# A 16-batch transformer kernel on one core: the first stage reordered, with matmuls of ones ahead of it

## The chip, the cores and the metric

The kernel runs on one NeuronCore of one Trainium2 chip. The time is device microseconds of one execution; the median of three runs counts. Before the change it is 1083.99 us (1082.79 to 1084.38).

## The reference

x has 16 batches of 512 tokens with 128 features, in float32. Two layers follow each other, each an attention-like part and a feed-forward part, all four with a layer norm before and the sum after.

```python
def _layernorm(x, axis=-1, eps=1e-05):
    m = jnp.mean(x, axis=axis, keepdims=True)
    v = jnp.var(x, axis=axis, keepdims=True)
    return (x - m) / jnp.sqrt(v + eps)

# layer 0, attention part (mixer)
B = x @ W2 + b2                                # 16 columns
C = x @ W3 + b3
delta = softplus(x @ W1 + b1)
y = x * delta * sum_n(B * C)                   # what the einsums come to
# layer 0, feed-forward part: weights replaced by their signs times a mean size
alpha = mean(abs(w), axis=1);  bw = w + (alpha * sign(w) - w)
out = gelu(x @ bw1.T + b1) @ bw2.T + b2        # 128 -> 512 -> 128
# layer 1: attention with running sums of K V, then 8 experts (128 -> 512 -> 512 -> 128), top 2 per token
x = x + mixer(norm(x)); x = x + ffn0(norm(x)); x = x + attn1(norm(x)); x = x + experts(norm(x))
```

## The kernel before, in words

A batch of 512 tokens is four blocks (T = 4) of 128 rows by 128 columns; all 16 batches stay in `xres` on the chip. The kernel has three stages, one after the other: the mixer and the first feed-forward part (0 to about 182 us), the attention with routing, and the experts. Only the first stage is changed. Each engine has its own program; they meet at semaphores. The order within an engine is written out by hand, and nothing overtakes.

The first stage is a software pipeline, `pipeline(engine, 4, 4, mixer_ffn)`: step i works on several batches at once. In step i

- VectorE finishes the mixer of batch i-2 (`mixer_y`, L1463 and L1466), normalises batch i for the mixer (`ln_apply` with v = 0, L456, which writes `xn`), takes statistics of batch i+1 (first norm) and of i-2 (second norm; L414, four instructions each), adds the bias to the projections of batch i-1 (`mixer_z`, L1447), multiplies and sums B and C, turns the statistics into mean and variance, adds the feed-forward result of batch i-4 to x (L1499), and normalises batch i-2 for the feed-forward part (`ln_apply` with v = 1, L456, which writes `xn2`, in the region buffer).
- GpSimd adds the mixer's result to x (L720) for batch i-2 and raises variances to the power -1/2 (`ln_power`, L449), once for either norm. Statistics of i-2 wait for L720.
- ScalarE applies gelu (L898, four per batch) for batch i-3, copies the transposed batch from PSUM (L866) and takes abs, exp and ln of batch i-1 (L908, L910, L912) for the softplus. It loads the table for exp and ln (L905) and that for gelu (L915) in each step.
- TensorE runs, in this order: `ffn_in` of batch i-3 (L1129, four products, eight instructions), the transposes of the first norm of batch i (L1086, from `xn`), a quarter of `ffn_out` of i-4 and half of that of i-3 (L1142, bias L1137), the mixer's projections of batch i (L1120), the transposes of the second norm of i-2 (L1086, from region), a quarter of `ffn_out`.

The moments come by hand out of the six numbers that bn_stats writes for a block (a count, a mean and a sum of squares for either half): `ln_halves` (L422, L423), `ln_means` (L431 to L433), `ln_variance` (L440), each behind a semaphore of the step before. `ln_apply` adds the negative mean and multiplies.

Ahead of the loop, and in its steps 0 and 1, the weights are set up. VectorE takes signs of the two feed-forward weights (`signs`, L1416 and L1420; negative signs in `bneg`), ScalarE sums the sizes (L872, L873), VectorE multiplies signs by sizes (`signed_scales`, L1426 to L1434, at the end of step 0) and adds the rest (`lay_out`, L1441, at the end of step 1). TensorE transposes weights in its own `lay_out` (L1093 to L1111), behind step 1. GpSimd writes constants first (L656 to L684), `ones_bf` among them; VectorE's first statistics wait for the end of the memsets, TensorE's first instruction for all constants. SP issues the loads; their order isn't touched.

Of the kernel before, what the change touches and what calls it, by code (L numbers as in the profile page):

```python
# [15 lines left out]
P = 128  # L16
# [23 lines left out]
def build(nc, x_in, W1, b1, W2, b2, W3, b3, fw1, fb1, fw2, fb2, Wq, Wk, Wv, Wc, Ltri,  # L40
# [26 lines left out]
    with ExitStack() as ctx:  # L67
# [39 lines left out]
        nalpha = sb("nalpha", [P, HC + 1])  # L107
# [3 lines left out]
        both = [sb(f"both{v}", [P, T, 2]) for v in range(2)]  # L111
        diff = [sb(f"diff{v}", [P, T]) for v in range(2)]
        diffsq = [sb(f"diffsq{v}", [P, T]) for v in range(2)]
        nmean = sb("nmean", [P, 2, T])
        var = sb("var", [P, 2, T])
# [78 lines left out]
        absjunk, at = carve(at, 2, H)  # L194

# [101 lines left out]
        consts = sem("consts")  # L297
        lmask = sem("lmask")
# [12 lines left out]
        ln_both = sem2("ln_both")  # L311
# [94 lines left out]
        SETUP_STEP = 1  # L406
        WLOADS = (2, 1, 2)
# [9 lines left out]
        def ln_halves(dve, *norms):  # L417


            for v, n in norms:  # L420
                dve.wait_ge(ln_stats[v], n + 1)
                dve.tensor_tensor(both[v][:, :, :], stats[v][:, :, 1:3], stats[v][:, :, 4:6], ALU.add)  # L422
                dve.tensor_tensor(diff[v][:, :], stats[v][:, :, 1], stats[v][:, :, 4], ALU.subtract)\  # L423
                    .then_inc(ln_both[v], 1)

        def ln_means(dve, *norms):

            for v, n in norms:
                dve.wait_ge(ln_both[v], n + 1)
                after(dve, ln_done[v], n)  # L430
                dve.tensor_scalar(nmean[:, v, :], both[v][:, :, 0], -0.5, None, ALU.mult)  # L431
                dve.tensor_scalar(var[:, v, :], both[v][:, :, 1], 1.0 / D, EPS, ALU.mult, ALU.add)
                dve.scalar_tensor_tensor(diffsq[v][:, :], diff[v][:, :], 0.25, diff[v][:, :], ALU.mult, ALU.mult)\  # L433
                    .then_inc(ln_moments[v], 1)

        def ln_variance(dve, *norms):

            for v, n in norms:
                dve.wait_ge(ln_moments[v], n + 1)
                dve.tensor_tensor(veps[:, v, :], var[:, v, :], diffsq[v][:, :], ALU.add).then_inc(ln_veps[v], 1)  # L440

        def ln_moments_of(dve, *norms):

            for step in (ln_halves, ln_means, ln_variance):
                step(dve, *norms)
# [28 lines left out]
        def experts(engine, expert):  # L474

            for e in range(NE):
                expert(e, e % 2)

# [384 lines left out]
        def _(act):  # L863
# [4 lines left out]
            def sums_of_sizes():  # L868
# [4 lines left out]
                act.activation(absjunk[:, 1, :], fw2raw, ACT.Abs, accum_out=absum[:, HC:HC + 1]).then_inc(abs_done, 1)  # L873

# [206 lines left out]
        def _(pe):  # L1081
# [7 lines left out]
            def lay_out():  # L1089
# [13 lines left out]
                pe.wait_ge(sign_done, 4)  # L1103
# [62 lines left out]

            pe.wait_ge(consts, 3)
# [241 lines left out]
        def _(dve):  # L1409
            fw = [fw1raw.rearrange("p c d -> p (c d)"), fw2raw]  # L1410

            def signs():

                dve.wait_ge(fload, 32)
                for w in range(2):
                    last = dve.tensor_scalar(bpos[:, w, :], fw[w], 0.0, None, ALU.is_gt)  # L1416
                last.then_inc(sign_done, 1)
                dve.wait_ge(sign_done, 1)
# [459 lines left out]
```

## Time and profile before

| | before |
|---|---|
| median of 3 runs | 1083.99 us |
| profiled execution | 1080.74 us, span 1078.9 us |
| TensorE busy | 1037.3 us (96%) |
| VectorE busy | 850.8 us (79%) |
| ScalarE busy | 558.2 us (52%) |
| GpSimd busy | 566.3 us (52%) |
| mean granted clock of TensorE | 0.992 |

The span runs from the first to the last instruction; the profiled execution's time is 1.84 us longer. Busy shares are means over three stages with different limits. In the first stage VectorE is busy 9 tenths or more in most slices (its row of the page begins 7999994), as TensorE is. In the views, PE is TensorE, PEld its weight loads, DVE VectorE, ACT ScalarE, POOL GpSimd.

### The profile page before, as it was taken

What the parts mean: (1) busy time and instruction counts of PE and PEld (TensorE: products, weight loads), DVE (VectorE), ACT (ScalarE), POOL (GpSimd) and SP (SyncE); (2) the same over time, 40 slices, a digit from 0 to 9 for tenths busy, and PEclk for the clock granted to TensorE, in tenths of its full rate; (3) what the DMA queues carried; (4) which work ended last, traced back from release to release, by engine and by line L of the source; (5) the groups of instructions that cost most, each with busy time, mean ns of one, the idle gap of its engine ahead of it and who ended that gap; (6) DMA issues with size and microseconds to landing.
All of it is one profiled execution on the core that took longest, in us unless ns stands there. A gap on an engine that the chain in (4) does not pass through costs nothing.

```text
span 1078.9 us, 25586 instructions
## 1 busy us (share of the span) xinstructions
PE 1037.3 (96%) x7495; PEld 901.1 (84%) x7495; DVE 850.8 (79%) x2758; ACT 558.2 (52%) x1271; POOL 566.3 (52%) x633
## 2 busy tenths in 40 slices
PE   5999999999999999889999999999999999999995
PEld 4677776566666666789999999999999999999994
DVE  7999994999999999867676676776776776776663
ACT  4888885455455454544354454544544544544442
POOL 5333333448888888755544445445445444444443
PEclk9999999999999999899999999999999999999998
DMA  5100000011111113233432324224333323322221
GB/s 159 43 1 0 0 0 1 10 33 40 56 53 40 55 51 100 74 100 78 89 51 51 79 46 89 46 41 94 51 50 74 52 50 75 52 30 31 31 30 15
DMA packets 76434, 54.43 MB, mean 50 GB/s; under 512 B 7924, under 2 KB 70600, under 8 KB 76360
## 3 DMA queue, kind: packets, MB, share of 16 engines
q0 software_dynamic: 26176, 26.89, 14.9%
q1 hardware_dynamic: 50184, 26.66, 9.0%
q8 instruction: 34, 0.56, 0.2%
q14 instruction: 40, 0.33, 0.1%
HBM read 26.90 MB, written 26.62 MB: 50 GB/s over the span
## 4 chain that ended last, share of the span: by engine, by line
PE 81%; DVE 8%; issue 3%; ACT 3%; POOL 2%; DMA 1%; DVEq 0%; POOLq 0%; SPq 0%; ACTq 0%
PE ps L1313 11%; PE ps L1315 11%; PE ps L1314 11%; PE ps L1225 9%; PE ps L1178 4%; PE ps L1129 4%; PE ps L1305 3%; PE ps L1338 3%; PE ps L1340 3%; PE ps L1339 3%; PE ps L1306 3%; PE ps L1307 3%; PE ps L1213 2%; PE ps L1142 2%; PE ps L1086 2%
## 5 line engine op out<-in xcount | busy, mean ns | idle before, releaser
L1313 PE MATMUL ps<-g1h,wh 128*128 128x256 f32 x1072 | 313.7, 293 | 2.5 <-ACT region L1027 2.0
L1315 PE MATMUL ps<-g1h,wl 128*128 128x256 f32 x1072 | 301.9, 282 | 0.0
L1314 PE MATMUL ps<-g1l,wh 128*128 128x256 f32 x1072 | 301.4, 281 | 0.0
L802 POOL DMA_INDIRECT out_dram<-region,ids_cur x132 | 210.4, 1594 | 147.5 <-DVE region L1737 108.8
L1313 PEld LDWEIGHTS ps<-g1h,wh 128*128 128x128 f32 x1072 | 201.7, 188 | 3.8 <-issue 2.1
L1314 PEld LDWEIGHTS ps<-g1l,wh 128*128 128x128 f32 x1072 | 202.3, 189 | 0.0
L1315 PEld LDWEIGHTS ps<-g1h,wl 128*128 128x128 f32 x1072 | 201.7, 188 | 0.0
L1032 ACT ACTIVATE region<-ps,ebias 128x256 f32<-128x256 f32 x67 | 31.9, 475 | 241.3 <-PE ps L1340 241.3
L747 POOL DMA_INDIRECT dispatched<-xrow,idx x128 | 130.2, 1017 | 49.5 <-issue 31.5
L1021 ACT ACTIVATE region<-ps,ebias 128x256 f32<-128x256 f32 x268 | 113.0, 475 | 68.3 <-PE ps L1307 68.0
L1225 PE MATMUL ps<-region,tri 128*128 128x512 f32 x256 | 122.0, 599 | 2.0 <-DVE region L1531 1.5
L1723 DVE TENSOR_TENSOR g2l<-region,g2h 128x256 fp32r<-128x256 f32 x268 | 115.4, 431 | 9.2
L1723 DVE TENSOR_TENSOR g1l<-region,g1h 128x256 fp32r<-128x256 f32 x268 | 114.0, 425 | 9.3
L1027 ACT ACTIVATE region<-ps,ebias 128x256 f32<-128x256 f32 x268 | 105.2, 474 | 14.6 <-PE ps L1315 13.9
L537 POOL TENSOR_TENSOR region<-region 128x1024 f32<-128x1024 f32 x48 | 93.0, 1955 | 36.9 <-ACT region L931 36.1
L1721 DVE CAST g2h<-region 128x256 fp32r<-128x256 f32 x268 | 82.6, 308 | 15.1 <-ACT region L1027 13.7
L1531 DVE TENSOR_TENSOR region<-ps,region 128x512 f32<-128x512 f32 x128 | 85.7, 682 | 7.0 <-PE ps L1225 6.9
L1716 DVE TENSOR_TENSOR xl<-ps,xh 128x256 fp32r<-128x256 f32 x67 | 28.5, 425 | 68.7 <-ACT xh L1014 68.5
L1721 DVE CAST g1h<-region 128x256 fp32r<-128x256 f32 x268 | 76.9, 287 | 5.2 <-PE ps L1315 3.4
L1737 DVE COPY region<-ps 128x256 f32<-128x256 f32 x67 | 28.4, 425 | 65.1 <-PE ps L1346 63.7
L449 POOL TENSOR_TENSOR rstd<-veps,neghalf 128x4 f32<-128x4 f32 x33 | 35.9, 1089 | 80.6 <-DVE veps L440 80.6
L1305 PE MATMUL ps<-xh,wh 128*128 128x256 f32 x268 | 77.2, 288 | 0.7 <-DVE xl L1716 0.7
(215 smaller groups left out, 2316.5 us busy)
## 6 DMA issues: line engine op xcount, KB each, us to landing
region<-dispatched SPq DMA_DIRECT2D x67, 132.0 KB
wraw<-in_L_ffn_W_dram POOLq DMA_DIRECT2D x24, 256.0 KB
dispatched<-padrow SPq DMA_DIRECT2D x36, 132.0 KB
xres<-in_L_attn_x_dram SPq DMA_DIRECT2D x16, 256.0 KB, 2.9
out_dram<-xres SPq DMA_DIRECT2D x16, 256.0 KB, 2.4
wraw<-in_L_ffn_W_dram POOLq DMA_DIRECT2D x6, 512.0 KB, 4.4
out_dram<-region,ids_cur POOLq DMA_INDIRECT x132
dispatched<-xrow,idx POOLq DMA_INDIRECT x128, 2.3
```

Source lines behind the costliest of these rows:

```text
L537: return engine.tensor_tensor(kv[KV_OF[t]].rearrange("p (h e d) -> p h e d", e=HD, d=HD), k4.to_broadcast([P, NH, HD, HD]), v4.to_broadcas ...
L747: pool.indirect_dma_start(out=xdisp, out_offset=bass.IndirectOffsetOnAxis(ap=idx[u][:, k, t:t + 1], axis=0), in_=xrow[u][:, t, :], in_offs ...
L802: pool.indirect_dma_start(out=out, out_offset=bass.IndirectOffsetOnAxis(ap=ids_of[:, s:s + 1], axis=0), in_=rows_of[:, s, :], in_offset=No ...
L1021: act.activation(g1f[:, c, :], l1_ps[c % 2][:, :], ACT.Gelu, bias=ebias[p][:, c:c + 1])\
L1027: act.activation(g2f[:, c, :], l2_of(g, c), ACT.Gelu, bias=ebias[p][:, EC + c:EC + c + 1])\
L1225: pe.matmul(cum_ps[half][:, :], tri[:, :], kv[KV_OF[t]][:, half * HALF:half * HALF + HALF], start=True, stop=True).then_inc(k_cum, 1)
L1305: pe.matmul(bank, wh[p][:, cols], xh[:, :], start=True, stop=False)
L1313: pe.matmul(bank, wh[p][:, at2:at2 + P], g1h[:, k, :], start=(k == 0), stop=False)
L1314: pe.matmul(bank, wh[p][:, at2:at2 + P], g1l[:, k, :], start=False, stop=False)
L1315: last = pe.matmul(bank, wl[p][:, at2:at2 + P], g1h[:, k, :], start=False, stop=(k == EC - 1))
L1721: dve.tensor_copy(gh[:, c, :], gf[:, c, :]).then_inc(hi, 1)
L1723: dve.tensor_tensor(gl[:, c, :], gf[:, c, :], gh[:, c, :].bitcast(F32), ALU.subtract).then_inc(lo, 1)
```

## The change

It does five things, all in the first stage.

1. TensorE multiplies ones by ones 26 times (128 x 512 columns in bf16, into a PSUM bank that is free) before it waits for the constants. GpSimd writes `ones_bf` first, with a semaphore of its own.
2. VectorE's order in a step: statistics of batch i+1 and `mixer_z` now come before the normalisation of batch i. In steps 0 and 1 ("opening") the normalisation stays ahead of the statistics; in step 1 `mixer_z` comes before both.
3. Mean and variance come from bn_aggr, four per norm, and one addition of epsilon; the six small operations go. They follow directly behind the second norm's statistics. `ln_apply` subtracts the mean.
4. The signs are two activations of ScalarE, behind the sums of sizes. The scales are positive now, and the sum of signs goes.
5. Semaphore counts follow from this (`sign_done` reaches 3, not 4).

```diff
@@ GpSimd @@
+            pool.memset(ones_bf[:, :], 1.0).then_inc(ones_made, 1)
             pool.memset(ident[:, :], 0.0)
             pool.memset(tri[:, :], 1.0)
-            pool.memset(ones_bf[:, :], 1.0)
@@ ScalarE, sums_of_sizes @@
+                act.activation(bsign[:, 0, :], fw1raw.rearrange("p c d -> p (c d)"), ACT.Sign)
+                act.activation(bsign[:, 1, :], fw2raw, ACT.Sign).then_inc(sign_done, 1)
@@ TensorE @@
+            pe.wait_ge(ones_made, 1)
+            for _ in range(WARM):                      # WARM = 26
+                pe.matmul(ps[7][:, :], ones_bf[:, :], ones_bf[:, :].unsqueeze(1).to_broadcast([P, T, D]), start=True,
+                          stop=True)
             pe.wait_ge(consts, 3)
             pipeline(pe, 4, 4, mixer_ffn)
@@ moments (ln_halves, ln_means go) @@
+        def ln_moments_of(dve, v, n):
+
+            wait_apart(dve, consts, (ln_stats[v], n + 1), *([(ln_done[v], n)] if not isinstance(n, int) or n else []))
+            for t in range(T):
+                last = dve.bn_aggr(aggr[:, v, t, :], stats[v][:, t, :])
+            last.then_inc(ln_moments[v], 1)
+
+        def ln_variance(dve, v, n):
+
+            dve.wait_ge(ln_moments[v], n + 1)
+            dve.tensor_scalar(veps[:, v, :], aggr[:, v, :, 1], EPS, None, ALU.add).then_inc(ln_veps[v], 1)
...
-                last = dve.tensor_scalar(dst[:, t, 0:D], x[:, t, :], nmean[:, v, t:t + 1], rstd[:, v, t:t + 1],
-                                         ALU.add, ALU.mult)
+                last = dve.tensor_scalar(dst[:, t, 0:D], x[:, t, :], aggr[:, v, t, 0:1], rstd[:, v, t:t + 1],
+                                         ALU.subtract, ALU.mult)
@@ VectorE, set-up @@
-            def signs():
...
+                dve.wait_ge(sign_done, 1)
+                for c in range(HC):
+                    dve.scalar_tensor_tensor(bpos[:, 0, c * D:c * D + D], bsign[:, 0, c * D:c * D + D], alpha[:, c:c + 1],
+                                             fw1raw[:, c, :], ALU.mult, ALU.subtract)
...
@@ VectorE, mixer_ffn @@
                 if live(i - 2):
                     mixer_y(i - 2, u)
-                if normed(i):
-                    after(dve, a_y, i - 1)
-                    ln_apply(dve, 0, i, x_normed(i), xn[u], 2)
-
+                if at_setup(i):
+                    mixer_z(i - 1, 1 - u)
+                if opening(i):                         # i <= 1
+                    ln_apply(dve, 0, i, x_of(i), xn[u], 2)
                 if normed(i + 1):
                     ln_statistics(dve, 0, i + 1, x_normed(i + 1),
                                   loaded(i + 1, 1 - u) if live(i + 1) else (f_x, 1))
+                if live(i - 1) and not at_setup(i):
+                    mixer_z(i - 1, 1 - u)
+                if normed(i) and not opening(i):
+                    after(dve, a_y, i - 1)
+                    ln_apply(dve, 0, i, x_normed(i), xn[u], 2)
                 if live(i - 2):
                     ln_statistics(dve, 1, i - 2, x_of(i - 2), (a_x, i - 1))
-                if live(i - 1):
-                    mixer_z(i - 1, 1 - u)
-                if live(i - 2):
-                    ln_halves(dve, (1, i - 2))
+                    ln_moments_of(dve, 1, i - 2)
                 if live(i - 1):
                     mixer_bc(i - 1, 1 - u)
                 if live(i - 2):
-                    ln_means(dve, (1, i - 2))
+                    ln_variance(dve, 1, i - 2)
                 if live(i - 1):
                     mixer_sum(i - 1)
-                if live(i - 2):
-                    ln_variance(dve, (1, i - 2))
                 if normed(i + 1):
-                    ln_halves(dve, (0, i + 1))
-                    ln_means(dve, (0, i + 1))
+                    ln_moments_of(dve, 0, i + 1)
```

## Rows read from the trace of the kernel before

**Rows 1.** Windows by step: length; PE, PEld, DVE, ACT, POOL busy; clock, DMA.

```profile
29.27:38.94 9.67, 9.14 (x49) 6.20 (x50) 8.66 (x38) 8.33 (x12) 3.39 (x3) 1.00 0.24 70
38.94:48.84 9.90, 9.74 (x60) 7.14 (x58) 9.49 (x40) 8.30 (x12) 3.58 (x3) 1.00 0.01 2
48.84:58.37 9.53, 9.51 (x60) 7.16 (x58) 8.88 (x38) 8.29 (x12) 3.41 (x4) 1.00 0.01 2
38.94:155.66 116.72, 115.41 (x687) 85.74 (x685) 110.53 (x457) 99.51 (x133) 41.59 (x36) 1.00 0.00 0
```

**Rows 2.** Timeline by engine, one long step: start, length, line, idle before.

```profile
97.40 3.94 PE L1129 MATMUL ps<-xnT,bw1T 128*128 128x512 f32 x8
101.18 0.60 PE L1086 MATMUL ps<-ident,xn 128*128 128x128 f32 x4
102.51 0.38 PE L1137 MATMUL ps<-fb2rows,ones_bf 128*128 128x512 bf16 x1
102.72 1.95 PE L1142 MATMUL ps<-bw2T,region 128*128 128x128 f32 x16
106.00 0.66 PE L1086 MATMUL ps<-ident,region 128*128 128x128 f32 x4 [0.24 <-DVE region L456]
...
98.45 2.14 DVE L456 TENSOR_SCALAR xn<-xres,nmean,rstd 128x128 f32 x4 [0.25 <-DVE region L1466]
100.50 1.63 DVE L414 BATCH_NORM_STATS2 stats<-xres 128x6 f32 x8
102.06 0.87 DVE L1447 TENSOR_TENSOR region<-ps,bcat 128x320 f32<-128x320 f32 x2
105.93 0.68 DVE L1463 SCALAR_TENSOR_TENSOR region<-region 128x512 f32<-128x512 f32 x1
107.83 2.09 DVE L456 TENSOR_SCALAR xn<-xres,nmean,rstd 128x128 f32 x4
...
105.19 0.63 ACT L912 ACTIVATE region<-region 128x512 f32<-128x512 f32 x1
...
98.47 1.26 POOL L720 TENSOR_TENSOR xres<-xres,region 128x512 f32 x1 [1.55 <-DVE region L1466]
```

**Rows 3.** Timeline of the first 30 us.

```profile
6.89 1.27 POOL L449 TENSOR_TENSOR rstd<-veps,neghalf 128x4 f32<-128x4 f32 x1
8.18 0.19 ACT L873 ACTIVATION_READ_ACCUMULATOR region<-wraw 128x1 f32 x1
8.50 1.11 DVE L456 TENSOR_SCALAR xn<-xres,nmean,rstd 128x128 f32<-128x128 f32 x4
9.76 1.09 PE L1086 MATMUL ps<-ident,xn 128*128 128x128 f32 x4 [9.76 <-DVE xn L456]
11.12 0.16 DVE L1426 TENSOR_SCALAR nalpha<-absum 128x4 f32<-128x4 f32 x1
11.62 2.47 PE L1120 MATMUL ps<-wcat,xnT 128*128 128x160 f32 x8 [0.78 <-ACT xnT L866]
17.34 1.28 DVE L1441 TENSOR_TENSOR region<-wraw,region 128x512 f32<-128x512 f32 x2
25.00 1.32 PE L1120 MATMUL ps<-wcat,xnT 128*128 128x160 f32 x8 [0.77 <-ACT xnT L866]
27.95 0.63 PE L1086 MATMUL ps<-ident,region 128*128 128x128 f32 x4 [1.63 <-DVE region L456]
```

**Rows 4.** Timeline of the first stage's end, and bn_aggr in the second stage.

```profile
167.49 0.87 DVE L414 BATCH_NORM_STATS2 stats<-xres 128x6 f32<-128x128 f32 x4 [1.51 <-POOL xres L720]
169.25 1.02 POOL L449 TENSOR_TENSOR rstd<-veps,neghalf 128x4 f32<-128x4 f32 x1 [1.87 <-DVE veps L440]
183.39 0.38 DVE L1597 BATCH_NORM_AGGREGATE aggr<-stats 128x2 f32<-128x6 f32 x4
```

**Rows 5.** Second stage: windows view, and the statistics in the groups by line.

```profile
187.00:400.00 213.00, 212.31 (x1158) 139.34 (x1157) 205.99 (x655) 105.58 (x276) 161.41 (x122) 1.00 0.13 41
...
L414 DVE BATCH_NORM_STATS2 stats<-xres 128x6 f32 x80 | 17.1, 277 | 0.0
```

More of the change, by code:

```diff
@@ L106, in build @@
         absum = sb("absum", [P, HC + 1])
-        nalpha = sb("nalpha", [P, HC + 1])
+        alpha = sb("alpha", [P, HC + 1])
         stats = [sb(f"stats{v}", [P, T, 6]) for v in range(2)]
[L111 to L115, printed above, removed]
         veps = sb("veps", [P, 2, T])
@@ L194, in build @@
         absjunk, at = carve(at, 2, H)
+        bsign, at = carve(at, 2, H)
         def raw(at, *shape):
@@ L297, in build @@
         consts = sem("consts")
+        ones_made = sem("ones_made")
         lmask = sem("lmask")
@@ L406, in build @@
         SETUP_STEP = 1
+        WARM = 26
         WLOADS = (2, 1, 2)
@@ L415, in ln_statistics @@
             last.then_inc(ln_stats[v], 1)
[L417 to L445, printed above, removed]
+        def ln_moments_of(dve, v, n):
[6 more added lines that the diff above has]
+            dve.tensor_scalar(veps[:, v, :], aggr[:, v, :, 1], EPS, None, ALU.add).then_inc(ln_veps[v], 1)
         def ln_power(pool, v, n):
@@ L477, in experts, with opening @@
                 expert(e, e % 2)
+        def opening(i):
+            return isinstance(i, int) and i <= SETUP_STEP
         def at_setup(i):
@@ L1410, in _ @@
             fw = [fw1raw.rearrange("p c d -> p (c d)"), fw2raw]
[L1412 to L1421 removed]
             def signed_scales():
                 dve.wait_ge(abs_done, 1)
[L1426 to L1427 removed]
+                dve.tensor_scalar(alpha[:, 0:HC], absum[:, 0:HC], 1.0 / D, None, ALU.mult)
+                dve.tensor_scalar(alpha[:, HC:HC + 1], absum[:, HC:HC + 1], 1.0 / H, None, ALU.mult)\
                     .then_inc(scale_done, 1)
                 dve.wait_ge(scale_done, 1)
[L1430 removed]
+                dve.wait_ge(sign_done, 1)
                 for c in range(HC):
[L1432 removed]
+                    dve.scalar_tensor_tensor(bpos[:, 0, c * D:c * D + D], bsign[:, 0, c * D:c * D + D], alpha[:, c:c + 1],
                                              fw1raw[:, c, :], ALU.mult, ALU.subtract)
[L1434 removed]
+                dve.scalar_tensor_tensor(bpos[:, 1, :], bsign[:, 1, :], alpha[:, HC:HC + 1], fw2raw,
                                          ALU.mult, ALU.subtract).then_inc(sign_done, 1)
             def lay_out():
[L1439 removed]
+                dve.wait_ge(sign_done, 2)
                 for w in range(2):
@@ L1503, in mixer_ffn @@
                 if normed(i + 1):
-                    ln_variance(dve, (0, i + 1))
+                    ln_variance(dve, 0, i + 1)
                 if at_setup(i + 1):
@@ L1513, in _ @@
             ln_statistics(dve, 0, 0, x_of(0), loaded(0, 0))
-            ln_moments_of(dve, (0, 0))
-            signs()
+            ln_moments_of(dve, 0, 0)
+            ln_variance(dve, 0, 0)
             pipeline(dve, 4, 4, mixer_ffn, early=2)
```

12 lines of the change are left out of this document (1 added, 11 removed).

## The prediction

> **What bounds the kernel now.** I read the page's busy table first (TensorE 96% of the span), then the windows view step by step, then the timeline of one step on all engines, and last the first 30 us and the end of the first stage. "Step i" is one call of mixer_ffn(i); I let it begin at its ffn_in (L1129).
>
> In the loop the steps alternate, about 9.9 and 9.53 us long (38.94 to 48.84 and 48.84 to 58.37 [rows 1]). TensorE is the bound of both: 9.51 of 9.53 us busy in the short one. In the long one VectorE is busy 9.49 us and hands over late: the transposes L1086 of the second norm sit idle until VectorE's L456 is done (106.00 [rows 2]). The reason stands in the same group: the four L456 of the first norm, at 98.45, take 2.14 us, where four of the same form at 8.50 take 1.11 [rows 3]. They start together with GpSimd's addition L720 (98.47, 1.26 us) and get going when it ends. So 1.0 us of VectorE is lost in each step, and every second step pays about 0.4 of it.
>
> In the first 30 us the path runs through VectorE, ScalarE and back, and TensorE works at half pace, its lower level of 1.2 GHz: the same eight L1120 take 2.47 us at 11.62 and 1.32 at 25.00 [rows 3] (the level shows in such durations; the clock column of the windows says 1.00 throughout). The price fell after dense setup work on TensorE.
>
> At the end of the stage (164 to 173 us) one chain without overlap sets the time: addition, statistics, power, L456, transposes [rows 4]. Behind it TensorE is busy 212.31 of 213 us [rows 5], so what the first stage gains arrives at the end.
>
> **The change, part by part.**
>
> *Order in the loop.* VectorE now does: y(i-2), statistics of i+1, z(i-1), then the normalisation of i. The addition L720 starts 0.27 after y ends and lasts 1.26, so it is over 1.53 after y; statistics and z take 0.78 and 0.79 (100.50 to 102.06 is two statistics; 0.87 less the overlap of neighbours, which is 0.08, is z [rows 2]), together 1.57. The normalisation then finds the addition finished: 1.03 instead of 2.05. That statistics are not held up by GpSimd has one row: in the second stage, where GpSimd multiplies for 161 of 213 us [rows 5], L414 has a mean of 277 ns; four in 0.87 us stand in the first [rows 4]. VectorE's sum per step falls from 9.49 to about 8.5, and the second norm's L456 is no longer late.
>
> What is late next? The first norm's normalisation, which now stands behind statistics and z. Against the start of its step: y begins 105.93 - 97.40 = 8.53 after the start of the step before, 0.11 after ScalarE's L912 is through; y 1.86 (105.93 to 107.83, less the gap), statistics 0.78, z 0.79, a gap of 0.1, L456 1.03 (1.11 less the overlap), handover 0.12: 13.21 less the step length T. TensorE reaches these transposes 101.18 - 97.40 = 3.78 after the start [rows 2]. With T = 9.53 they are ready at 3.68, 0.1 early. If they come later by d, T = 9.48 + d/2, because a longer step also moves y.
>
> I take 9.53 (d up to 0.1). The 12 steps from 38.94 to 155.66 now take 116.72 (mean 9.727 [rows 1]), then 114.4, and 0.4 more because the loop is entered with y about 0.4 late (below): **1.9 us gained**. Bounds: d = 0.5 gives 9.73 and no gain; TensorE's own 9.5 per step gives 2.7.
>
> *Moments.* Four bn_aggr and one addition replace six small operations per norm. The trace has bn_aggr: four in 0.38 us (183.39 [rows 4]). The old chain from the statistics' end (167.49 + 0.87 = 168.36) to the power at 169.25 is 0.89; the new one is a wait of 0.11, bn_aggr 0.38, a handover inside VectorE of under 0.1, an addition of 0.15: 0.74. In the loop this is covered (VectorE has 1 us to spare); at the stage's end it is on the path once: **0.15 gained**, between -0.2 and 0.4.
>
> *Head, until ffn_in(0).* First norm: the power at 6.89 waits for GpSimd's own constants, so it stays; it runs 1.0 instead of 1.27 (VectorE's signs are gone), and L456 starts at 8.0 instead of 8.50. The 2.0 us of signs on VectorE lay beside this wait, so their removal brings only that 0.5. L456 ends at 9.05, statistics at 9.83, moments at 10.45; signed_scales starts 0.67 before its present 11.12, and so VectorE's step 1 does too: at 12.5 (some 13.2 now). It needs ScalarE's signs: two 128x512 activations after 8.37 (8.18 + 0.19) at 0.63 each (L912 [rows 2]): 9.6, covered by 0.8. Sign itself is in no row; bounded by one such activation from below and by two more table loads of 1.28 (the kind ScalarE has in every step) from above, which would put it at 12.2 and cost 1.6. I take the activation's price, the nearest row.
>
> *Ones on TensorE.* 26 matmuls of 128x512 in bf16. Start to start one takes 0.21 at the higher level (102.51 to 102.72 [rows 2]) and so 0.42 at the lower; they start near 1.2 (an estimate: one short memset after GpSimd's start). They end between 6.7 and 12.1; I take 9 (some at each level). TensorE's first real work, the transposes of batch 0, is due at 9.2. Cover: z(0), now first in VectorE's step 1, is due at 12.5; transposes 0.6, copy 0.7, L1120 1.3 bring it to 11.8. So the ones may end 0.7 late for nothing.
>
> Step 1: z(0) to 13.3, L456 to 14.45, statistics to 15.2, bc, sum, moments to 16.1, lay_out (1.28 [rows 3]) to 17.4. ScalarE: copy at 15.2, three activations to 17.75 (0.3 earlier than now). y(0) at 17.85 instead of about 18.6 (behind lay_out's 17.34 + 1.28), ends 19.7; statistics, z(1), L456 of batch 2 to 22.4 (without the stall of the old order; its power comes from GpSimd near 18.6, unchanged, since lay_out on GpSimd waits for the same loads). Transposes 0.6 instead of 1.1, copy 23.1, table load 1.28, activations to 26.95. Second norm of batch 0: statistics 23.2, moments, power 25.0, L456 to 26.1, transposes from 26.2 (now 27.95) to 26.7. The later of the two, ScalarE's 26.95, sets the copy: ffn_in(0) at 27.65 instead of 29.27: **1.6 gained**. Bounds 0 (below) and 2.2 (if the copy followed the transposes at once).
>
> Step 3 now takes 9.67, of which TensorE works 9.14 [rows 1]; the transposes of the second norm no longer wait: **0.5 gained** (0 to 0.6). y(2) then comes 0.65 before its step instead of 1.03, the 0.4 of above.
>
> Sum: 1.6 + 0.5 + 1.9 + 0.15 = 4.2 (rounded). The profiled execution took 1080.74 (span 1078.9 and 1.84 around it) and would take 1076.5; the median of the runs is 3.25 above it, 1083.99. I take the gain off the median: **1079.8**, from 1078.5 to 1081.5 within this case.
>
> The clock is the place to weigh a rule. The row: after the higher level is reached, an idle stretch of 1.63 us before 27.95 leaves it there (four transposes in 0.63, against 1.09 at 9.76 [rows 3]). The Trainium skill ("TensorE: Matmul & The Clock Gate", What's actually happening) says that the throttled level is the default, that activity releases it, and that an idle engine goes back. By the row alone the ones' effect lasts through the head and the sum is 4.2; by the page it may be lost in the thin stretch after the ones, which is the second rival.
>
> **The rivals.**
>
> *Late normalisation takes the place of the late second norm.* If new waits on VectorE add d = 0.5, the step is 9.73 as now. For it: a margin of 0.1 only, and idle stretches on VectorE of 0.25 (98.45) and 0.11 (105.93) at single waits [rows 2]. Against: the wait for y between y and L456 is gone. Gain 1.6 + 0.5 + 0.15: about 2.3, 1081.7.
>
> *The level falls back after the ones.* Between 12 and 14.5 us TensorE would have nothing to do, longer than the 1.63 shown. Then the transposes of batches 1 and 2 cost 0.5 more each, both on the path, and ffn_in(0), 3.8 us long, runs partly at half pace (0 to 3.4 more). Gain from 3.2 to -0.2; in the middle 1.5, 1082.5.
>
> *The ones never raise the level.* They end at 12.1: transposes 13.3, copy 14.1, L1120 to 16.7 (2.47), so z(0) begins 4.2 after its 12.5, and all behind it. That alone eats the sum of 4.2; the lower pace of the transposes of batches 1 and 2 costs 1 more: 1085.
>
> *Slower: GpSimd's addition holds up statistics as it does L456 now.* One mechanism: statistics begin when y ends, in the addition's whole 1.53. Then d = 1.5, T = 10.2, 12 steps cost 5.7 more, less 2.3: 1087.4. It decides from d = 0.9 on (T = 9.92, where 12 x 0.19 eats the 2.3). For it: L456 does just this; against: the 277 ns [rows 5].
>
> **How the numbers follow.** Forecast 0.65; late normalisation 0.15; level falls back 0.10; no rise 0.05; statistics held up 0.05. The range reaches from 1077.6 (head 2.2, steps 2.7, the rest at its best) to 1083.2, which takes in the first two rivals' middles and leaves out the last two and some of each tail, under 2 in 10. A change is told from none beyond 0.2%, 2.2 us. Faster by more: 0.62 of the forecast, 0.09 of the first rival (it stands at the edge), 0.05 of the second: 0.76. Within: 0.03 + 0.06 + 0.05 + 0.03 = 0.17. Slower: 0.02 of the third and 0.05 of the fourth: 0.07.
>
> **What would show it.** Right: the first norm's four L456 near 1.05 us in every step with GpSimd's addition ended before; L1129 starts 9.5 to 9.6 apart without alternation; the ones ended by 10 us, the first transposes of batch 0 in about 0.6; ffn_in(0) near 27.6; the last power of the stage some 4 us before the 169.25 of [rows 4]. Wrong: TensorE idle before the first norm's transposes (first rival); transposes or L1129 at double price after 12 us (second); ones at 0.42 throughout (third); L414 stretched beside L720 (fourth); or a second stage that does not keep the shift.

## The result, and the profile after

The changed kernel takes 1077.58 us (median of five runs, 1076.32 to 1078.36) where the kernel before takes 1083.09 in the same session (five runs, 1081.43 to 1084.38): a ratio of 0.9948, 95% interval 0.9934 to 0.9961, a gain of 5.5 us. The forecast was 1079.8 with a range from 1077.6. The direction came; the time lies 2.2 us below the forecast and 0.02 us below the range.

| | before | after |
|---|---|---|
| median of the runs | 1083.09 us | 1077.58 us |
| profiled execution, span | 1080.74, 1078.9 us | 1076.32, 1074.2 us |
| VectorE busy | 850.8 us | 832.8 us |
| ffn_in(0) begins (L1129, now L1113) | 29.27 us | 27.43 us |
| step 3 | 9.67 us | 9.12 us |
| the 12 steps behind it | 116.72 us | 114.55 us |
| first qkv product (the attention stage begins) | 181.39 us | 176.71 us |

The two traces differ by 4.7 us, and all of it lies in the first stage: 1.84 up to ffn_in(0), 0.55 in step 3, 2.17 in the twelve steps, 0.12 at the end. From the first qkv product to the last instruction both take 897.5 us.

From the page of after: TensorE's busy time with its share, then the shares of the chain that ended last by engine.

```profile
PE 1038.9 (97%) x7521; PEld 899.6 (84%) x7521; DVE 832.8 (78%) x2721; ACT 558.7 (52%) x1273; POOL 565.5 (53%) x633
...
PE 88%; DVE 3%; POOL 2%; issue 2%; ACT 2%; DMA 1%; POOLq 0%; SPq 0%; DVEq 0%
```

The kernel stays bound by TensorE. The windows view by step, columns as in [rows 1]:

```profile
27.43:36.55 9.12, 9.10 (x49) 6.12 (x50) 7.44 (x36) 8.30 (x12) 3.30 (x3) 1.00 0.36 102
36.55:46.31 9.76, 9.73 (x59) 7.08 (x58) 8.85 (x39) 8.38 (x12) 3.30 (x3) 1.00 0.01 3
46.31:55.84 9.53, 9.51 (x60) 7.16 (x58) 7.95 (x37) 8.30 (x12) 3.29 (x3) 1.00 0.01 2
36.55:151.10 114.55, 114.35 (x686) 85.78 (x685) 97.87 (x435) 99.58 (x133) 39.54 (x36) 1.00 0.00 0
```

One long step remains (the first of the twelve); from there on every step is 9.52 to 9.53 long, without the alternation of [rows 1], and TensorE is busy 114.35 of 114.55 us. VectorE has lost 12.7 us in the twelve steps (110.53 to 97.87). Why is seen in the timeline of one step (start, length, engine, line):

```profile
93.60 1.14 DVE L1443 SCALAR_TENSOR_TENSOR region<-xn,region 128x128 f32<-128x128 f32 x4
...
94.65 0.87 DVE L411 BATCH_NORM_STATS2 stats<-xres 128x6 f32 x4
...
95.01 1.27 POOL L702 TENSOR_TENSOR xres<-xres,region 128x512 f32 x1 [2.27 <-DVE region L1443]
...
95.43 0.87 DVE L1424 TENSOR_TENSOR region<-ps,bcat 128x320 f32<-128x320 f32 x2
...
96.22 1.11 DVE L435 TENSOR_SCALAR xn<-xres,aggr,rstd 128x128 f32 x4
...
97.72 0.60 PE L1070 MATMUL ps<-ident,xn 128*128 128x128 f32 x4
...
102.14 0.60 PE L1070 MATMUL ps<-ident,region 128*128 128x128 f32 x4
```

GpSimd's addition (L702, 95.01 to 96.28) now lies beside statistics and z, which take what they take elsewhere, 0.87 each. The four L435 start as it ends and take 1.11 where they took 2.14 [rows 2]. Neither group of transposes shows idle time before it.

The timeline of the head, in the order of the prediction's steps:

```profile
1.16 7.89 PE L1153 MATMUL ps<-ones_bf 128*128 128x512 bf16 x26 [1.16 <-POOL ones_bf L638]
...
7.58 0.61 ACT L856 ACTIVATE region<-wraw 128x512 f32<-128x512 f32 x1
...
9.22 0.63 PE L1070 MATMUL ps<-ident,xn 128*128 128x128 f32 x4 [0.18 <-DVE xn L435]
...
10.63 1.32 PE L1104 MATMUL ps<-wcat,xnT 128*128 128x160 f32 x8 [0.78 <-ACT xnT L848]
...
12.40 0.88 DVE L1424 TENSOR_TENSOR region<-ps,bcat 128x320 f32<-128x320 f32 x2
...
14.39 0.66 PE L1070 MATMUL ps<-ident,xn 128*128 128x128 f32 x4 [2.43 <-DVE xn L435]
...
15.73 2.50 PE L1104 MATMUL ps<-wcat,xnT 128*128 128x160 f32 x8 [0.69 <-ACT xnT L848]
...
17.55 0.92 DVE L1440 SCALAR_TENSOR_TENSOR region<-region 128x512 f32<-128x512 f32 x1 [0.28 <-ACT region L896]
...
26.11 0.63 PE L1070 MATMUL ps<-ident,region 128*128 128x128 f32 x4 [1.12 <-DVE region L435]
...
27.43 3.98 PE L1113 MATMUL ps<-xnT,bw1T 128*128 128x512 f32 x8 [0.69 <-ACT xnT L848]
```

The ones end at 9.05, and batch 0 finds TensorE at 2.4 GHz: L1104 in 1.32 where it took 2.47 [rows 3]. z(0) begins at 12.40, y(0) at 17.55. TensorE is then idle for 2.43 us, and batch 1's L1104 takes 2.50 again: the level fell, as in the second rival. It costs nothing there: the transposes at 14.39 still take 0.66, L1104 ends at 18.2, and VectorE takes up z(1) only at 20.35. By 26.11 TensorE is at 2.4 GHz again (transposes in 0.63, ffn_in(0) in 3.98).

At the stage's end the statistics' end (162.94 + 0.87) and the power stand 0.76 apart, 0.89 in [rows 4]:

```profile
162.94 0.87 DVE L411 BATCH_NORM_STATS2 stats<-xres 128x6 f32<-128x128 f32 x4 [1.52 <-POOL xres L702]
...
164.57 1.02 POOL L428 TENSOR_TENSOR rstd<-veps,neghalf 128x4 f32<-128x4 f32 x1 [1.73 <-DVE veps L424]
```

So the terms of the sum are nearly all there, and two questions are left: which part of the change carries which gain, and why the medians stand 5.5 apart when the traces stand 4.7 apart.

### The profile page after: what moved, and what is told of

It reads as the page before. It is cut to its first block, busy times and chain, and to the rows that moved or that the text cites. A ratio compares the mean times of both kernels' runs of the same rounds, so it can differ in the third digit from the quotient of the medians.

```text
span 1074.2 us, 25600 instructions
## 1 busy us (share of the span) xinstructions
PE 1038.9 (97%) x7521; PEld 899.6 (84%) x7521; DVE 832.8 (78%) x2721; ACT 558.7 (52%) x1273; POOL 565.5 (53%) x633
## 4 chain that ended last, share of the span: by engine, by line
PE 88%; DVE 3%; POOL 2%; issue 2%; ACT 2%; DMA 1%; POOLq 0%; SPq 0%; DVEq 0%
PE ps L1301 11%; PE ps L1303 11%; PE ps L1302 11%; PE ps L1213 9%; PE ps L1113 6%; PE ps L1126 5%; PE ps L1166 4%; PE ps L1326 3%; PE ps L1293 3%; PE ps L1328 3%; PE ps L1327 3%; PE ps L1295 3%; PE ps L1294 3%; PE ps L1070 2%; PE ps L1201 2%
## 5 line engine op out<-in xcount | busy, mean ns | idle before, releaser
L1326 PE MATMUL ps<-g2h,wh 128*128 128x256 f32 x268 | 76.6, 286 | 1.4 <-DVE g2l L1699 1.1
```

The costliest lines, as they stand in the source:

```text
L1326: pe.matmul(l3_ps[:, :], wh[p][:, at3:at3 + D], g2h[:, k, :], start=(k == 0), stop=False)
```

## The experiments

"Stage" below is the start of the first qkv product in the trace: 181.39 before, 176.71 after. Medians are compared within one session, where all kernels share the runs of before.

### The changed kernel once more

No edit: is the distance that of the traces or that of the medians?

> The changed kernel itself, timed once more. The trace shows the whole gain in the first stage: 1.84 us until ffn_in(0), 0.55 in step 3, 2.17 in the twelve steps, 0.12 at the stage's end, 4.68 together; the medians moved by 5.51. Theory A: the 0.8 between them is spread from run to run, and this timing gives a gain of 4.2 to 5.2 us, nearer to 4.7 than to 5.5. Theory B: the change gains about 0.8 more in the later stages than one profiled execution shows; then it is 5.3 or more again.

Measured: 1078.06 (1076.49 to 1080.54, six runs), before 1083.48 (23 runs, 1081.52 to 1085.72); ratio 0.9951 [0.9938, 0.9965], a gain of 5.4. Stage 177.04: the trace has 4.35 less, the medians 5.4. The excess is not of one session.

### Without the ones

```diff
-            pe.wait_ge(ones_made, 1)
-            for _ in range(WARM):
-                pe.matmul(ps[7][:, :], ones_bf[:, :], ...)
             pe.wait_ge(consts, 3)
```

> The changed kernel without the 26 matmuls of ones; all else stays. Theory A (the ones buy the head's gain): the first work on TensorE runs at half pace, z(0) comes 1.2 us later, y(0) 1.8 later, ffn_in(0) starts near 29.5 instead of 27.43, the steps behind stay at 9.53; gain over the kernel before 2.4 to 3.0 us. Rival (the order and the removed signs alone buy it): ffn_in(0) near 27.6 to 28, gain 4.2 or more.

Measured: 1079.16 (1077.85 to 1081.46), ratio 0.996 [0.9947, 0.9972], a gain of 4.3 where 2.4 to 3.0 was expected; the changed kernel, timed beside it, stands only 1.1 below (1078.06). The steps stay at 9.53. The profiled execution, the slowest of its five, shows something that I had not thought of:

```profile
25.37 1.35 PE L1104 MATMUL ps<-wcat,xnT 128*128 128x160 f32 x8 [0.69 <-ACT xnT L848]
27.84 0.94 PE L1070 MATMUL ps<-ident,region 128*128 128x128 f32 x4 [1.12 <-DVE region L435]
29.47 6.35 PE L1113 MATMUL ps<-xnT,bw1T 128*128 128x512 f32 x8 [0.69 <-ACT xnT L848]
```

ffn_in(0) starts at 29.47, as expected, but takes 6.35 us instead of 3.98, and stage is 181.06. TensorE had been at its upper level (the products at 25.37 take 1.35) and lost it behind an idle stretch of 1.12 us: the transposes take 0.94, between the 0.63 of the upper level and the 1.09 of the lower. This became the main question.

### The old order of VectorE from step 2 on

```diff
+                if normed(i) and not opening(i):
+                    after(dve, a_y, i - 1)
+                    ln_apply(dve, 0, i, x_normed(i), xn[u], 2)
                 if normed(i + 1):
                     ln_statistics(dve, 0, i + 1, ...)
...
-                if normed(i) and not opening(i):
-                    after(dve, a_y, i - 1)
-                    ln_apply(dve, 0, i, x_normed(i), xn[u], 2)
```

(z(i-1) also goes back behind the second norm's statistics.)

> The changed kernel with the order of before in VectorE's steps from 2 on: normalisation, statistics, then z. Theory A (the order frees the normalisation from GpSimd's addition): the four L456 of the first norm take 2.05 to 2.15 us again, the steps alternate between 9.5 and 9.9 to 10, twelve of them take 116.7 instead of 114.55, step 3 about 9.6; gain over the kernel before about 2.0 us (1.2 to 2.4). Rival (VectorE had time enough once the moments were cheaper, the order is worth nothing): steps of 9.53 and a gain of 4 or more.

Measured: 1083.61 (12 runs), ratio 1.0008 [0.9997, 1.0018]: with everything else of the change in place, no gain that shows, where 1.2 to 2.4 was expected. In its timeline the stall is back:

```profile
97.61 2.14 DVE L435 TENSOR_SCALAR xn<-xres,aggr,rstd 128x128 f32 x4 [0.25 <-DVE region L1443]
97.63 1.26 POOL L702 TENSOR_TENSOR xres<-xres,region 128x512 f32 x1 [1.61 <-DVE region L1443]
```

The same form, 2.14 beside the addition and 1.11 behind it. The steps alternate again (9.53 and 9.78 or 9.79), twelve take 115.45 (116.7 was expected), stage 179.83. That is 1.6 less than before's, which the medians don't show; the profiled execution, 1081.52, is one of the fastest of its twelve.

### The parts alone

Ones alone on before (the ones, `ones_made` and the memset's place):

```diff
+            pe.wait_ge(ones_made, 1)
+            for _ in range(WARM):
+                pe.matmul(ps[7][:, :], ones_bf[:, :], ...)
             pe.wait_ge(consts, 3)
```

> The kernel before with only the ones added (and ones_bf written first). Theory A (the ones help only where z(0) waits for TensorE, which it does in the new order alone; in the old one VectorE's queue with the signs and the two additions of lay_out sets y(0)): ffn_in(0) between 28.8 and 29.3, gain 0 to 0.6 us. Rival (the higher level alone is the head's gain): ffn_in(0) near 27.5, gain 1.5 to 2.

Measured: 1084.07 (11 runs), ratio 1.0004 [0.9995, 1.0013]; ffn_in(0) at 29.43 (28.8 to 29.3 was expected), stage 181.50. Nothing: z(0) starts at 14.92 in its timeline, 1.7 us after its products have ended, behind VectorE's own work (12.40 in the changed kernel).

Order alone on before:

```diff
-                if normed(i):
+                if normed(i) and opening:
                     ln_apply(dve, 0, i, x_normed(i), xn[u], 2)
                 if normed(i + 1):
                     ln_statistics(dve, 0, i + 1, ...)
+                if live(i - 1):
+                    mixer_z(i - 1, 1 - u)
+                if normed(i) and not opening:
+                    ln_apply(dve, 0, i, x_normed(i), xn[u], 2)
                 if live(i - 2):
                     ln_statistics(dve, 1, i - 2, ...)
```

> The kernel before with only VectorE's new order in steps from 2 on (statistics, z, normalisation); moments by hand, signs on VectorE, no ones. Theory A (the order alone frees the steps): first norm's L456 near 1.1 us, steps of 9.53 without alternation, twelve in 114.4 to 114.9; ffn_in(0) between 28 and 28.8, since the stall of step 2 is gone too; the stage 2.7 to 3.6 us shorter in the trace. Rival (the order needs the cheaper moments as well): steps alternate, twelve in 115.5 or more.

Measured, one execution: 1078.59, ffn_in(0) at 28.91, steps of 9.53 behind a first one of 9.75, stage 178.26. The twelve steps in the windows view:

```profile
37.98:152.52 114.54, 114.34 (x686) 85.78 (x685) 99.93 (x459) 99.54 (x133) 39.56 (x36) 1.00 0.00 0
```

The order alone shortens the stage by 3.1 us.

Aggregated moments alone on before:

```diff
-                dve.tensor_tensor(both[v][:, :, :], stats[v][:, :, 1:3], stats[v][:, :, 4:6], ALU.add)
...
+                for t in range(T):
+                    last = dve.bn_aggr(aggr[:, v, t, :], stats[v][:, t, :])
```

> The kernel before with bn_aggr and one addition instead of the six small operations, at the same places in VectorE's order; nothing else. By the sum of the prediction it is worth 0.15 us at the stage's end and nothing in the loop: steps alternate between 9.53 and 9.9 to 10, twelve in 116.2 to 116.9. Rival (the moments free VectorE): twelve in 115 or less.

Measured, one execution: 1082.53, stage 181.76, and the twelve steps:

```profile
38.95:156.16 117.21, 115.44 (x687) 85.74 (x685) 109.52 (x434) 99.49 (x133) 42.04 (x36) 1.00 0.00 0
```

They take 117.21 (116.72 before), a miss for the 116.2 to 116.9 that was expected. Fewer instructions, and no gain: the first norm's normalisation still takes 2.14 there. VectorE's time was not what the long steps paid for, its stall was.

Read together, by stage: order alone -3.1, ones alone +0.1, moments alone +0.4, everything but the order -1.6, everything -4.7 to -4.3. The ones pay only where VectorE takes z(0) early. The signs' move to ScalarE was not tried alone.

### Sixty ones instead of 26

```diff
-        WARM = 26
+        WARM = 60
```

> The changed kernel with 60 matmuls of ones instead of 26. They end 34 x 0.215 = 7.3 us later, at 16.4; the first transposes start then instead of at 9.22. The cover of the prediction is 0.7 (VectorE wants z(0) at 12.4 and TensorE has it ready at 11.95 now: 0.45 in the trace). So z(0) begins 6.5 to 6.8 late, near 19.1, and ffn_in(0) at 33.5 to 34.3, the stage 6 to 7 us longer. If the ones could run longer for nothing, ffn_in(0) would stay below 29.

Measured, one execution: 1086.31. Rows of TensorE's timeline:

```profile
1.16 14.99 PE L1153 MATMUL ps<-ones_bf 128*128 128x512 bf16 x60 [1.16 <-POOL ones_bf L638]
15.98 0.60 PE L1070 MATMUL ps<-ident,xn 128*128 128x128 f32 x4
...
32.19 1.03 PE L1070 MATMUL ps<-ident,region 128*128 128x128 f32 x4 [1.12 <-DVE region L435]
```

The 34 more take 7.1 us (14.99 against 7.89), 0.21 each as priced at the higher level, and ffn_in(0) starts at 33.91, as expected; it then takes 6.27, half pace again, so the stage is 8.7 longer and not 6 to 7. The 26 end 0.2 before the first transposes are due: the count is at its edge.

### The stall at the experts

Where do executions of one kernel differ? Behind the first few, the experts' tiles start 9.0 to 10 us apart, and alike in all traces of the first session, but for one or two tiles between 521 and 546 us: 9.0 us is usual there, and it is 10.65 in before, 11.27 in after, up to 12.45 and 10.66 with the ones alone. In the timeline of after, GpSimd's loads of the third expert's weights and its copy of the next rows' numbers, the load of these rows by SP, and TensorE's wait:

```profile
523.31 0.63 POOL L281 DMA_DIRECT2D wraw<-in_L_ffn_W_dram  x1 [1.38 <-issue]
523.93 1.33 POOL L286 DMA_DIRECT2D wraw<-in_L_ffn_W_dram  x2
525.25 0.79 POOL L283 DMA_DIRECT2D wraw<-in_L_ffn_W_dram  x1
526.02 0.57 POOL L286 DMA_DIRECT2D wraw<-in_L_ffn_W_dram  x1
526.57 0.22 POOL L756 COPY ids_next<-region 128x2 int32<-128x2 int32 x1
...
527.00 0.37 SPq L577 DMA_DIRECT2D region<-dispatched  x1
```

```profile
532.50 0.20 PEld L1282 LDWEIGHTS ps<-ident,region 128*128 128x128 f32 x2 [2.25 <-DMA region<-dispatched]
```

Five issues in a row hold GpSimd for 3.3 us. Its copy stands behind them, SP's load of the next tile's rows waits for the copy, and TensorE waits 2.25 us for the rows. The edit issues them in three parts, behind tiles 9, 10 and 11, in either kernel:

```diff
-            for t in range(3, FULL):
-                add_rows(t, 2)
-            pool.wait_ge(w_split, 2 * PIECES)
             third_expert = expert_at(pool, 2)
-            for third in range(3):
-                load_weights(pool, third_expert, third, w_loaded)
+            for t in range(3, FULL):
+                add_rows(t, 2)
+                if t >= FULL - 3:
+                    third = t - (FULL - 3)
+                    pool.wait_ge(w_split, PIECES + 2 * third + 2)
+                    load_weights(pool, third_expert, third, w_loaded)
```

On before:

> The kernel before, with one thing changed far behind the first stage: the loads of the third expert's weights are no longer issued by GpSimd in one go (five loads between two tiles, near 524 to 527 us) but in three parts, behind tiles 9, 10 and 11. In six profiled executions everything up to there and behind it keeps its length, and only the two or three tiles at 526 to 546 us differ: they stand 1.6 to 5.1 us longer than the 9.0 of the others, waiting for their rows. Theory A (this stall is what makes medians differ from traces, by chance of each execution): tiles there take 9.0 to 9.5, the median falls by 2 to 4.5 us against the kernel before, and the runs spread over 2.5 us or less instead of 4. Theory B (the spread comes from TensorE's level at the handover to the experts): median within 1 us of before, spread as before.

On the changed kernel:

> The changed kernel with the third expert's loads in three parts, as in the run before. Theory A: against that run it is faster by what the trace of the first stage shows, 4.7 us (4.2 to 5.2), since the chance stall is out of both. Theory B (the change gains in later stages too): 5.5 or more against that run.

Measured: before with the stagger 1081.8 (11 runs, 1079.7 to 1083.53), ratio 0.9974 [0.9964, 0.9984]; changed with it 1074.91 (five runs, 1074.25 to 1075.15), ratio 0.9909 [0.9895, 0.9924]; before as it was 1083.96. The tiles go at 9.0 to 9.4 in both, so the stall is settled (whether the rows were late by their later issue or by the traffic of the five loads is open: the edit changes both). The spread is not, on one side: 0.9 us for the changed kernel, 3.8 for before, where 2.5 or less was expected. And the distance is now 6.9, where 4.2 to 5.2 was expected. The trace of the staggered before shows where:

```profile
24.88 1.35 PE L1121 MATMUL ps<-wcat,xnT 128*128 128x160 f32 x8 [0.69 <-ACT xnT L867]
27.80 1.09 PE L1087 MATMUL ps<-ident,region 128*128 128x128 f32 x4 [1.57 <-DVE region L456]
...
29.58 6.06 PE L1130 MATMUL ps<-xnT,bw1T 128*128 128x512 f32 x8 [0.69 <-ACT xnT L867]
```

At 24.88 TensorE is at 2.4 GHz; after 1.57 us of idle time the transposes take 1.09 and ffn_in(0) 6.06 at 1.2 GHz, where the execution of [rows 3] kept its level over 1.63. The same schedule, then, gives 4 or 6 us by execution.

### Do the ones end the fall?

Staggered before with the ones, and staggered changed kernel without them (edits as above).

> The kernel before, with the third expert's loads in three parts and the ones ahead of the first stage; order, moments and signs as before. The profiled execution of the run with the loads in parts alone had TensorE at half pace in ffn_in(0) (6.06 us instead of 3.98, step 3 of 11.15 instead of 9.67); the one the prediction was made from had not. Theory C (the level falls before ffn_in(0) by chance of each execution where there are no ones, and the ones end that): here L1129 of batch 0 takes 3.98, the median falls by 0.5 to 2 us against 1081.8 of that run, and the spread from 3.8 us to about 1 to 2. Theory A as it stood (the ones are worth nothing in the old order): median within 0.4 of 1081.8, spread as there.

> The changed kernel with the third expert's loads in three parts and without the ones. Theory C: by the two profiled looks, z(0) and y(0) come late and ffn_in(0) starts near 29.5 in every execution, 1.7 us behind, and in a part of them it runs at half pace, 2.3 more: times between 1076.5 and 1079, spread over 2 us, median 1077 to 1078.5 against 1074.91 with the ones. Rival (the half pace stands in every execution without ones): 1078.5 to 1079.5 with a spread below 1.2.

Measured: with ones on before 1079.74 (eight runs, 1078.57 to 1082.32), and its profiled execution, the slowest, has ffn_in(0) at 6.09 all the same. So ones at 1 to 9 us do not guard the stretch at 27. Its median stands 2.1 below the 1081.8 of the staggered before, but that was another session, and the ratios to before are alike (0.997 [0.996, 0.9981] and 0.9974). Changed without ones 1077.88 (1077.16 to 1078.25): the ones are worth 3.0 by the medians of the two sessions (1074.91 with them), 0.8 of it outside the spans (their medians are 1075.0 and 1072.8); in the first session it was 1.1. Its profiled execution, its fastest, has ffn_in(0) at 29.19 and full pace, stage 178.48 against 177.09 with ones: 1.4 by the traces. The spread is 1.1, where over 2 was expected from executions with and without the fall.

### The thin stretch filled

Five products of ones, 1.24 us, ahead of the second norm's transposes of batch 0, in either staggered kernel:

```diff
                         pe.wait_ge(setup_copied, 7)
+                        for _ in range(5):
+                            pe.matmul(ps[7][:, :], ones_bf[:, :], ...)
```

> The staggered kernel before, and TensorE issues five products of the all-ones tile into a spare PSUM bank ahead of the second norm's transposes of batch 0, so that its idle stretch from about 26.3 to 27.8 us is filled. Theory C' (what the medians of before carry beyond its trace is a fall of TensorE's level in that thin stretch, which comes in some executions only, and makes ffn_in(0) take 6.1 us instead of 4.0): ffn_in(0) takes 3.9 to 4.1, the median falls from 1081.8 to 1079.4 to 1080.6, and the spread from 3.8 to 2 or less. Rival D (the level falls anyway, or the spread has another place): median 1081.2 to 1082.3, spread 3 or more.

> The staggered changed kernel with the same five products at the same place. Theory C': its looks never showed the fall, so nothing is won: 1074.5 to 1075.3, ffn_in(0) at 27.6 to 28.0 and 4.0 long, and the distance to the filled kernel before is near the 4.7 of the two good traces (4.3 to 5.5) instead of the 6.9 without the fill. Rival D: the distance stays at 6.3 or more.

Measured: before staggered and filled 1079.79 (six runs, 1078.39 to 1080.74), changed staggered and filled 1075.71 (six runs, 1074.5 to 1077.07), before 1083.0. The distance is 4.1, where it was 6.9; 0.8 of the 2.8 is the changed kernel, slower here. The filled before:

```profile
26.11 1.24 PE L1163 MATMUL ps<-ones_bf 128*128 128x512 bf16 x5
27.82 0.66 PE L1087 MATMUL ps<-ident,region 128*128 128x128 f32 x4 [0.46 <-DVE region L456]
29.16 3.98 PE L1130 MATMUL ps<-xnT,bw1T 128*128 128x512 f32 x8 [0.69 <-ACT xnT L867]
```

Its median is 2.0 under the unfilled one's, as the fall's 2.1 (6.06 less 3.98) would have it if most executions had it; the changed kernel gains nothing. Three numbers miss: the spread is 2.35 and not under 2, the distance is 0.2 under its bound of 4.3, and the filled changed kernel is 0.4 above its bound, with a spread of 2.6 that it did not have unfilled. Across the sessions the ratios to before (0.9974 and 0.9961) overlap, and the staggered before with ones stood as low (1079.74) without a fill, so the median by itself does not show the fall's share.

TensorE's granted clock shows more. From 27 to 54 us, in before and in the staggered before (the clock is the third number from the end):

```profile
27.00:54.00 27.00, 24.65 (x131) 16.58 (x132) 25.23 (x103) 22.80 (x31) 9.36 (x8) 1.00 0.15 43
```

```profile
27.00:54.00 27.00, 24.64 (x116) 15.92 (x117) 22.67 (x90) 20.81 (x28) 9.34 (x8) 0.87 0.14 40
```

An estimate from these two: 0.13 less over 27 of 1081 us takes 0.003 off the mean clock of an execution with the fall. Every timed execution has such a mean. In the eleven of the staggered before it is 0.988 to 0.993 (0.990 in the profiled one, which has the fall), in the six of the filled one 0.993 to 0.996. Of the 62 executions of before in the sessions of the experiments, 53 have 0.991 or less (median 0.989), where the execution that the prediction was read from has 0.992. So the fall is in most executions of before, as far as a mean can say it: the place of a fall shows only in a trace.

Part of what is left may lie at the handover to the experts, where TensorE has another thin stretch. One row each, the filled before and the filled changed kernel:

```profile
444.14 2.07 PE L1206 MATMUL ps<-wproj,region 128*128 128x128 f32 x8 [0.33 <-ACT region L940]
```

```profile
439.31 1.16 PE L1194 MATMUL ps<-wproj,region 128*128 128x128 f32 x8 [0.75 <-ACT region L924]
```

Half pace in the one, full in the other. From the last qkv product to the span's end the three staggered traces with 2.07 take 655.7 to 656.2, the four with 1.16 take 654.6 to 655.4: about 1 us. In all, nine traces have 2.07 and seven 1.16, the five of the changed order with 26 ones and full parts all 1.16. So the equal 897.5 us of the two first traces are two differences that cancel: before has the half pace here (its first tile lasts 13.01, after's 12.33), after the longer stall (11.27 against 10.65).

### A version that beats both

The staggered changed kernel, with half of the last quarter of `ffn_out` of i-4 issued between the second and the third product of `ffn_in` of i-3:

```diff
                 for c in range(HC):
+                    if c == 2 and between is not None:
+                        between()          # ffn_out of i-4, last quarter, c = 0, 1
                     if c >= 2:
```

> As the run before, and TensorE issues half of the last quarter of ffn_out(i-4) between the second and the third product of ffn_in(i-3), where it now waits 0.2 us for ScalarE's first gelu behind its table load. If that wait is what is left above TensorE's own work, steps fall from 9.53 to 9.35 to 9.45, twelve from 114.55 to 112.2 to 113.4, 1.2 to 2.3 us in all. Rival: gelus of the third and fourth product come 0.2 later, ScalarE's exp and ln with them, and the transposes wait for VectorE: steps of 9.53 or more, no gain.

Measured: 1072.17 (four runs, 1071.89 to 1072.37), ratio 0.9885 [0.9869, 0.9902], 2.7 under the staggered changed kernel. Its windows view over twelve steps, and one step:

```profile
36.92:147.99 111.07, 111.07 (x687) 85.70 (x685) 97.14 (x433) 99.17 (x133) 39.63 (x36) 1.00 0.00 0
```

```profile
92.51 1.94 PE L1116 MATMUL ps<-xnT,bw1T 128*128 128x512 f32 x4
94.29 0.61 PE L1137 MATMUL ps<-bw2T,region 128*128 128x128 f32 x4
94.73 1.88 PE L1116 MATMUL ps<-xnT,bw1T 128*128 128x512 f32 x4
96.45 0.60 PE L1071 MATMUL ps<-ident,xn 128*128 128x128 f32 x4
```

The eight products of `ffn_in` take 1.78 and 1.72 from their start to what follows, 3.50, where they took 3.78 in one piece (93.94 to 97.72): the third and fourth waited for gelu to empty a PSUM bank (their weight loads, at 95.90 and 96.66, stood idle 0.84 and 0.47 us for L882), and part of that wait is now filled with products that were due anyway. Steps are 9.25, and twelve take 111.07 where 112.2 to 113.4 was expected.

## Why the prediction was right, and where it was wrong

**Order in the loop: right.** 1.9 was forecast, 2.17 came (12 x 9.53 and 0.2 at the entry, where 0.4 was put). The first norm's transposes are ready 0.27 before TensorE reaches them (97.33 + 0.12 against 97.72), not 0.1: the first rival never came near. Statistics beside the addition take 0.87, so the slower rival falls; the old order alone brings stall and alternation back.

The Trainium skill ("SBUF — State Buffer", Who interferes with whom) says that VectorE and GpSimd share a port pair which one of them holds for a whole instruction: `tensor_scalar` can fall under it, a VectorE instruction with one SBUF input outside the two-port modes doesn't. The traces agree: L435 beside the addition 2.14 instead of 1.11, `bn_stats` 0.87 either way.

**Moments: right.** 0.15 forecast, 0.12 measured at the stage's end; alone they give as much there (25.60 from the end of the twelve steps to the first qkv product, 25.73 before) and lose more in the loop.

**Head: right in mechanism, 0.2 too small.** ffn_in(0) at 27.43 instead of 27.65; the forecast was 1.6, 1.84 came. The ones end at 9.05 (taken: 9), first transposes at 9.22 (9.2), z(0) 12.40 (12.5), y(0) 17.55 (17.85). Sign takes the 0.6 of its neighbour, with no table load. The fall of the level behind the ones came, and cost nothing there. Step 3 gave 0.55 for 0.5.

**The failed step: "the median of the runs is 3.25 above it, 1083.99. I take the gain off the median".** For the profiled execution 1076.5 was forecast and 1076.32 came. The sum was 4.2, the traces gave 4.68: 0.5 of the 2.2 us. The base was the median of three runs; they are the first three of the five, whose median is 1083.09: 0.9 more, and that is chance of the draw (off 1083.09 the forecast is 1078.9, and a range moved as far holds the result). The remaining 0.8 is the gain by medians (5.5) beyond that by traces (4.7). The step treats the distance from profiled execution to median as the same in both kernels. It is not: with five runs each it is 2.35 in before and 1.26 in the changed kernel (0.3 of the 1.1 is time outside the profiled spans, 1.84 and 2.12). All 67 timed executions of before lie at 1081.43 to 1086.76, above the profiled 1080.74; so the trace from which every term was read is an execution with full pace at ffn_in(0) and a short stall, better than the usual one. The fall of the level ahead of ffn_in(0) costs 2.1 to 2.4 us in the traces that have it; by the mean clocks most executions of before have it, and none of five traces of the changed kernel with its 26 ones (one of them filled) does. What the change thereby also removes was in no row, and no term stood for it. That the 0.8 is this fall is supported by the clocks and by the fill, and not shown outright. The range's lower end had no room for it either: the terms at their best (2.2, 0.6, 2.7 and 0.4) add up to 5.9, which is 1078.1, and the 0.5 from there to 1077.6 stands for no term.

**The rule on the clock.** The prediction took from one row that 1.63 us of idle time leave the level as it is. The staggered before lost it behind 1.57, the staggered before with ones behind 1.63, the change without ones and that with 60 behind 1.12. The Trainium skill ("TensorE: Matmul & The Clock Gate", What's actually happening) says that the gate's watch runs free and does not begin with the kernel, so that the moment of a change differs from run to run. The traces agree: one schedule shows ffn_in(0) at 3.98 in one execution and at 6.06 in another, and the changed kernel, traced twice, has batch 1's transposes at 0.66 once (14.39 us) and at 1.11 once (14.50 us).

**Left open.** How often the fall comes in before's executions: most kernels gave one trace, and the mean clocks only say that it is often. Why the changed kernel is spared: its idle stretch is shorter (1.12), but the change without ones has the same 1.12 and fell once in two traces, and so has that with 60 ones, which fell in its one. And what fills the spread of 2.4 to 2.6 that the filled kernels keep; in the changed one the slowest execution has a mean clock of 0.988 (1077.07) and the fastest 0.994 (1074.5), so the level at another place, such as the handover, is a candidate, and was not tried alone.

## What to carry to other kernels

Put a VectorE instruction that stalls beside GpSimd's behind those that don't: the order alone gave 3.1 of the stage's 4.7 us, and fewer instructions alone gave none (one execution each). Before you take a gain off a median, ask how the profiled execution stands among the timed ones; if it is faster than all of them, something that costs time is missing from its trace, and the change may move it. An idle stretch of TensorE of 1 to 2 us ahead of a long group of products is a risk even where the trace shows it harmless; five spare products there kept the mean clock of the staggered before at 0.993 or more in all six executions, and its median came out 2.0 us lower.

## What the runs showed of the hardware

- TensorE's level after the same idle stretch is a matter of the execution: 3.98 or 6.06 for the same eight products (24 to 30 us), 1.16 or 2.07 at the handover (440 us).
- The windows' clock column shows such a fall (0.88 and 0.78 for 20 to 30 and 30 to 40 us in the staggered before, 1.00 and 1.00 in before), but not the lower level ahead of the first rise: it says 1.00 for the first 20 us of both, where products of 128x160 take 2.47 to 2.50 instead of 1.32.
- Two Sign activations of 128x512 take 0.61 each between Abs and the exp of the softplus, without a table load of their own.
- GpSimd's power on 128x4 takes 1.05 at 6.87 where VectorE is idle, 1.27 at 6.89 where it computes signs [rows 3].
- Behind five DMA issues of GpSimd in a row (3.3 us) a tile takes 1.7 to 3.5 us longer than 9.0; with the same five in three parts at most 0.4.
